# Moving the x1 turn and two q/k units into the projection, the norms into the MLP stage, and pair 0 through the stages of the other pairs

## What was changed

The turning (transposition) of x1 moves ahead of the projection of `o`, into banks 0 to 2, and x1 is normalised by GpSimd instead of VectorE. The first two q/k units run before the last three tiles of that projection, which now use the banks of the `JOBS` list. Both `norms_back` run in the MLP stage. Pair 0's Tanh and Arctan run in the MLP stage too, with its powers and those of pair 1 behind it; the powers of pairs 2 and 3 go into steps 2 and 4 of the score stage. The key mass of pair 0 is summed at the start of the score stage instead of in the MLP stage, and three down products instead of one come ahead of step 0. Regrouping of `turned`, `turn` and `moments` into halves is left out.

```diff
@@ -760,37 +760,40 @@
 
 
 
-        STEPS_AT = [[], [("logs", 0)], [("logs", 1)],
-                    [("logs", 2), ("set", SIG_ATAN), ("tanh", 0)],
-                    [("atan", 0), ("set", LN_EXP), ("logs", 3)],
-                    [("ln", 0), ("logs", 4)], [("exp", 0), ("logs", 5)], [("logs", 6)]]
-
-        ANGLES_AT = {-1: (1, "tanh"), 1: (2, "tanh"), 3: (3, "tanh"), 5: (1, "atan"), 7: (2, "atan"), 9: (3, "atan")}
-
-        POWERS = [(1, "ln"), (1, "exp"), (2, "ln"), (3, "ln"), (2, "exp"), (3, "exp")]
-        MASS_AT = {0: 1, 1: 2, 3: 3}
-        RSTD2_AT = 2
-        BACK_AT = 1
-        K_AT = {1: (4, 5), 2: (6, 7)}
-        MASS_U_AT = {5: 0, 6: 1}
+        LOGS_AT = {1: 0, 2: 1, 3: 2, 4: 3, 5: 4, 6: 5, 7: 6}
+        POWERS_AT = {2: 2, 4: 3}
+
+        ANGLES_AT = {0: (0, "tanh"), 1: (1, "tanh"), 3: (2, "tanh"), 4: (3, "tanh"),
+                     6: (0, "atan"), 7: (1, "atan"), 8: (2, "atan"), 9: (3, "atan")}
+
+        POWERS = [(0, "ln"), (0, "exp"), (1, "ln"), (1, "exp")]
+        MASS_AT = {1: 1, 3: 2, 5: 3}
+        RSTD2_AT = 3
+        BACK_AT = {1: 0, 3: 1}
+        K_AT = {1: (0, 1), 2: (2, 3), 3: (4, 5), 4: (6, 7)}
         OUT_ON_DVE = {0, 1}
         LAST_AT = 3
+        QK_FIRST = 2
+        XT_BANKS = {"x1T": (0, 1, 2), "x2T": (2, 3, 0)}
         V_AT = {4: 0, 5: 1, 6: 2, 7: 3}
-        DOWN_AT = {-1: (0,), 0: (1,), 1: (2,), 2: (3,), 3: (4,), 4: (5,)}
+        DOWN_AT = {-1: (0, 1, 2), 1: (3,), 2: (4,), 3: (5,)}
         JOBS = []
-        for s in range(-1, G + 2):
...
-            if 0 < s <= G:
+            if s > 0:
                 JOBS.append(("out", s - 1, 0, o_ready, G, s - 1))
             if s > 1:
                 JOBS.append(("oT", s - 2, 0, oT_ready, G, s - 2))
             JOBS += [("down", t, -1, y_ready, NR, t) for t in DOWN_AT.get(s, ())]
             if s in V_AT:
                 JOBS.append(("v", V_AT[s], 1, v_ready, 4, V_AT[s]))
-        JOBS += [("x1T", n, 2, x1T_ready, 3, n) for n in range(3)]
-        JOBS += [("qk", u, 2, raw_ready, 8, u) for u in range(8)]
-        JOBS += [("x2T", n, 0, x2T_ready, 3, n) for n in range(3)]
+        JOBS += [("out", G - 1, 0, o_ready, G, G - 1), ("oT", G - 2, 0, oT_ready, G, G - 2)]
+        JOBS += [("proj", t, 0, h2_ready, NR, t) for t in range(LAST_AT)]
+        JOBS.append(("oT", G - 1, 0, oT_ready, G, G - 1))
+        JOBS += [("qk", u, 2, raw_ready, 8, u) for u in range(QK_FIRST)]
+        JOBS += [("proj", t, 0, h2_ready, NR, t) for t in range(LAST_AT, NR)]
+        JOBS += [("qk", u, 2, raw_ready, 8, u) for u in range(QK_FIRST, 8)]
...
@@ -900,21 +903,34 @@
                 pool.tensor_tensor(h_bias[:], h_bias[:], w.out_bias[:].unsqueeze(1).to_broadcast([P, NR, C]), ALU.add
                                    ).then_inc(hb_ready, 1)
 
+            def normalise1(g):
+
+                pool.wait_ge(mv1_ready, g + 1)
+                pool.wait_ge(rstd1_ready, g + 1)
+                for t in range(NR):
+                    pool.tensor_scalar(x1[:, t, :], h_in[:, t, :], mv1[:, t, 0:1], rstd1[:, t:t + 1],
+                                       ALU.subtract, ALU.mult).then_inc(x1_ready, 1)
+
             def body(it, before, now):
+                if 0 in now:
+                    scale_values(it, 0)
                 for s in range(G):
-                    if 0 in now and s in MASS_AT:
+                    if 0 in now and s == 3:
                         scale_values(it, MASS_AT[s])
-                    if 0 in now and s == 4:
-                        add_bias(it)
+                    if 2 in now and s == 4:
+                        normalise1(it + 2)
+                    if 0 in now and s == 5:
+                        scale_values(it, MASS_AT[s])
                     if 1 in now and s:
                         difference(it + 1, s - 1)
+                    if 0 in now and s == 1:
+                        scale_values(it, MASS_AT[s])
+                    if 0 in now and s == 6:
+                        add_bias(it)
                 if 1 in now:
                     difference(it + 1, G - 1)
                 for u in range(4 if 2 in now else 0):
                     q_heads(it + 2, u)
-
-                if 1 in now:
-                    scale_values(it + 1, 0)
@@ -1011,19 +1027,16 @@
                 if now == {2}:
                     act.preload_act_table_set(LN_EXP)
                 for s in range(G):
-                    if 0 in now and s not in OUT_ON_DVE:
+                    if 0 in now and s not in OUT_ON_DVE and s not in POWERS_AT:
                         weighted_out(it, s)
-                    if s == 2 and 2 in now:
+                    if s == 3 and 2 in now:
                         rstd(rstd1, mv1, mv1_ready, it + 2, rstd1_ready, rstd_order(it, 1))
-                    for step, n in STEPS_AT[s] if 1 in now else ():
-                        if step == "logs":
-                            logs(it + 1, n)
-                        elif step == "set":
-                            act.preload_act_table_set(n)
-                        elif step in ("tanh", "atan"):
-                            angle(it + 1, n, step)
-                        else:
-                            power(it + 1, n, step)
+                    if 1 in now and s in LOGS_AT:
+                        logs(it + 1, LOGS_AT[s])
+                    if 0 in now and s in POWERS_AT:
+                        power(it, POWERS_AT[s], "ln")
+                        weighted_out(it, s)
+                        power(it, POWERS_AT[s], "exp")
                     if 0 in now and s > 1:
                         out_turned(it, s - 2)
                 if 1 in now:
...
@@ -1183,19 +1201,25 @@
                     dve.wait_ge(hb_ready, it + 1)
                     if 0 in before:
                         dve.wait_ge(stored, 32 * it)
-                dve.tensor_tensor(h2[:, t, :], bank(t % 4, C), h_bias[:, t, :], ALU.add).then_inc(h2_ready, 1)
+                dve.tensor_tensor(h2[:, t, :], bank(4 + NUMBER["proj", t] % 4, C), h_bias[:, t, :], ALU.add).then_inc(h2_ready, 1)
 
             def body(it, before, now):
                 out_, score, proj = 0 in now, 1 in now, 2 in now
                 down = -1 in now
-                for t in DOWN_AT[-1] if down else ():
+                for t in (0, 1) if down else ():
                     result(it - 1, t)
+                if out_:
+                    key_mass(it, 0)
+                if down:
+                    result(it - 1, 2)
                 if proj:
                     if not out_:
                         moments1(it + 2)
                 for s in range(G):
                     if out_ and s in OUT_ON_DVE:
                         weighted_out(it, s)
+                    if proj and out_ and s == 2:
+                        moments1(it + 2)
                     if score:
                         clip(it + 1, s, 0)
                     if out_ and s:
@@ -1208,31 +1232,27 @@
                         result(it - 1, t)
                     if score and s in V_AT:
                         values(it + 1, V_AT[s])
-                    if proj and out_ and s == 1:
-                        moments1(it + 2)
-                    if proj and s == 6:
-                        normalise(x1, h_in, mv1, rstd1, mv1_ready, rstd1_ready, it + 2, x1_ready)
+                if proj:
+                    turned_high(x1T, "x1T", x1_tr, x1_high, it + 2)
                 if out_:
                     head_out(it, G - 1)
-                    for t in range(NR):
-                        residual(it, t, before)
                 if proj:
-                    turned(x1T, x1T_lo, "x1T", x1_tr, x1_high, x1T_ready, it + 2)
+                    turned_low(x1T, x1T_lo, "x1T", x1_high, x1T_ready, it + 2)
                 if out_:
-                    moments2(it)
+                    for tiles in (range(LAST_AT), range(LAST_AT, NR)):
+                        for t in tiles:
+                            residual(it, t, before)
+                        dve.wait_ge(h2_ready, NR * it + tiles[-1] + 1)
+                        stats_of(h2, tiles)
+                    means(mv2, mv2_ready)
                     normalise(x2, h2, mv2, rstd2, mv2_ready, rstd2_ready, it, x2_ready)
-                if proj:
-                    for u in range(4):
-                        qk_unit(it + 2, u)
-                if out_:
-                    turned(x2T, x2T_lo, "x2T", x2_tr, x2_high, x2T_ready, it)
+                    turned_high(x2T, "x2T", x2_tr, x2_high, it)
+                    turned_low(x2T, x2T_lo, "x2T", x2_high, x2T_ready, it)
                 for u in range(UNITS):
                     if out_:
                         mlp_unit(it, u)
                     for n in K_AT.get(u, ()) if proj else ():
                         qk_unit(it + 2, n)
-                    if score and u in MASS_U_AT:
-                        key_mass_of(it + 1, 0, MASS_U_AT[u])
 
             iterate(dve, body)
 
...
@@ -1271,12 +1289,15 @@
```

(125 more changed lines are left out.)

## What the kernel has to compute

```python
q, k = l2norm(heads(q)), l2norm(heads(k))          # 16 heads of 16
cos = einsum('bhsd,bhtd->bhst', q, k)
g = arccos(clip(cos, -1 + 1e-7, 1 - 1e-7))
a = (1 + g) ** (-3.2)
n_r, n_c = sum(a, -1), sum(a, -2)                  # key mass: n_c
p = a / n_r[..., None] / n_c[..., None, :]
p = p / sum(p, -1, keepdims=True)
h = h + merge(p @ v) @ w_out.T + b_out
x = layernorm(h)
h = h + (silu(x @ wg.T) * (x @ wu.T)) @ wd.T       # 256 -> 768 -> 256
```

## Baseline

| what | value |
| --- | --- |
| median of 3 runs (lowest to highest) | 1024.8 us (1023.74 to 1031.48) |
| the profiled execution | 1024.9 us, span 1022.5 us |
| one turn, table load to table load after the MLP (356.35 to 452.15 us) | 95.8 us |
| busy: TensorE / VectorE / ScalarE / GpSimd | 80% / 63% / 65% / 34% |
| chain that ended last: ScalarE / TensorE / VectorE | 31% / 27% / 17% |

### Its profile

How to read it: one execution, slowest core, us unless ns; L and a number is a source line. 1 busy time by engine, 2 the same in 40 slices (tenths; PEclk the granted TensorE clock), 3 DMA queues, 4 the chain that set the end, 5 groups by cost and what they waited for, 6 DMA issues and landing times.

```text
span 1022.5 us, 17258 instructions
## 1 busy us (share of the span) xinstructions
PE 814.7 (80%) x6962; PEld 657.5 (64%) x6962; DVE 648.0 (63%) x1464; ACT 668.4 (65%) x753; POOL 349.9 (34%) x256
## 2 busy tenths in 40 slices
PE   4979552666378988898899888888988898787797
PEld 3844221555266966786678677766966786586696
DVE  0565643463576687678767777776687677665552
ACT  0212120499996799689778977896799688767210
POOL 3032331256165037205620642265037204700100
PEclk9989765777579999999999999999999998998989
DMA  9730001101001000200100010001000000100000
GB/s 298 280 107 0 1 10 34 62 1 31 1 2 36 28 1 28 63 1 4 56 32 1 28 32 32 2 28 38 26 2 27 32 1 2 46 13 1 28 1 26
DMA packets 23309, 36.84 MB, mean 36 GB/s; under 512 B 1424, under 2 KB 20496, under 8 KB 23104
## 3 DMA queue, kind: packets, MB, share of 16 engines
q1 hardware_dynamic: 21344, 29.40, 8.5%
q0 software_dynamic: 1888, 6.36, 2.0%
HBM read 30.05 MB, written 10.75 MB: 40 GB/s over the span
## 4 chain that ended last, share of the span: by engine, by line
ACT 31%; PE 27%; DVE 17%; issue 4%; POOL 2%; DVEq 1%; DMA 0%; SPq 0%; ACTq 0%
PE ps L1335 11%; ACT scores L990 7%; ACT scores L993 5%; PE ps L1299 5%; DVE key_mass L1149 5%; ACT scores L944 4%; ACT ln_one_plus_cos L943 4%; ACT scores L974 3%; PE ps L1348 3%; PE ps L1390 2%; ACT scores L977 2%; POOL scores L887 2%; DVE stats L1063 2%; ACT L1022 2%; PE ps L1284 1%
## 5 line engine op out<-in xcount | busy, mean ns | idle before, releaser
L887 POOL TENSOR_TENSOR scores<-ln_one_plus_cos,scores 82x1312 f32<-82x1312 f32 x64 | 190.6, 2989 | 58.3 <-ACT scores L944 58.3
L1348 PE MATMUL ps<-w_down,hidden 128*128 128x256 f32 x576 | 148.4, 412 | 22.8 <-DVE h L1140 22.5
L880 POOL TENSOR_TENSOR v_weighted<-v_weighted 82x256 f32<-82x256 f32 x64 | 39.1, 611 | 330.8 <-DVE v_weighted L1152 330.8
L1348 PEld LDWEIGHTS ps<-w_down,hidden 128*128 128x128 f32 x576 | 114.8, 206 | 44.8 <-DVE h L1140 25.0
L1115 DVE TENSOR_SCALAR scores<-ps 82x656 f32<-82x656 f32 x128 | 104.8, 828 | 28.1 <-PE ps L1270 28.1
L1149 DVE TENSOR_REDUCE key_mass<-scores 82x16 f32<-82x1312 f32 x64 | 95.3, 1489 | 21.4 <-ACT scores L993 21.4
L1335 PE MATMUL ps<-x2T,w_gate_up 128*128 128x328 f32 x384 | 93.3, 324 | 7.2 <-DVE sigmoid L1131 4.0
L1335 PE MATMUL ps<-x2T_lo,w_gate_up 128*128 128x328 f32 x384 | 90.7, 318 | 5.8 <-DVE x2T_lo L1093 5.8
L1335 PE MATMUL ps<-x2T,w_gate_up_lo 128*128 128x328 f32 x384 | 90.3, 316 | 0.0
L984 ACT ACTIVATE sigmoid<-ps 128x328 f32<-128x328 f32 x96 | 42.1, 439 | 72.3 <-PE ps L1335 72.0
L1131 DVE TENSOR_TENSOR sigmoid<-ps,sigmoid 128x328 f32<-128x328 f32 x96 | 47.1, 491 | 65.8 <-ACT sigmoid L984 65.8
(11 more groups left out here) (189 smaller groups left out, 1689.0 us busy)
## 6 DMA issues: line engine op xcount, KB each, us to landing
h_in<-tokens SPq DMA_DIRECT2D x8, 640.0 KB, 4.4
h_bias<-tokens SPq DMA_DIRECT2D x8, 640.0 KB, 4.4
out<-h SPq DMA_DIRECT2D x8, 640.0 KB, 3.3
tokens<-in_txt SPq DMA_DIRECT2D x1, 4928.0 KB, 36.7
patches<-in_patches SPq DMA_DIRECT2D x1, 2304.0 KB, 23.7
patches<-in_patches SPq DMA_DIRECT2D x1, 1536.0 KB, 17.0
h_in<-tokens SPq DMA_DIRECT2D x8, 128.0 KB, 4.3
h_bias<-tokens SPq DMA_DIRECT2D x8, 128.0 KB, 4.3
```

The lines of the kernel that those rows point to most:

```text
L887: pool.tensor_tensor(sc[0:S, s, :], lnp[0:S, s % 2, :], sc[0:S, s, :], ALU.subtract).then_inc(x_ready, 1)
L1348: last = pe.matmul(bank(b, C), hid[:, k, ROWS[t]:ROWS[t] + P], w.d[:, k, :], start=(k == 0), stop=(k == HK - 1))
```

## On the chip

Change in run time: +10.3%.

| what | before | after |
| --- | --- | --- |
| median | 1024.8 us (5 runs) | 1131.7 us (5 runs) |
| ratio to before, 95% interval | | 1.1027 (1.0984 to 1.1069) |
| profiled execution, its time / its span | 1024.9 / 1022.5 us | 1137.4 / 1135.4 us |
| one full turn of the loop (mean of 5, from the table load ahead of the MLP stage to the next) | 95.8 us | 109.1 us |
| of one turn: MLP stage / score stage / projection | 26.5 / 47.7 / 21.7 us | 29.6 / 60.2 / 19.3 us |

The forecast was 1006 us, in 985 to 1030 us. The change cost 107 us. The profiled execution after the change is 6 us above its median, and the two spans differ by 112.9 us: five full turns give 5 x 13.3 = 66.7 us, the first turn with an output 15.7 us, the last two that score or weigh 10.3 and 10.5 us, the filling of the pipeline ahead of them 11.5 us, the tokenizer 0.6 us, and the tail gives 2.4 us back.

A forecast was written before the change was run, and what follows sets the result against it. ScalarE was taken to bound the score stage, with VectorE nearly bounding it after the change. Per turn, -7.3 + 5.5 of new stalls and -1 net of projection and MLP gave about -2.8 us, times seven turns: 1006 us, range 985 to 1030.

The forecast's parts named there:

- new stalls of 5.5 us a turn: Start of score stage: ScalarE stands 2 to 3 us before the first logs, 2 to 3 more for sample 2's copy.
- 7.3 us of ScalarE work taken out: Score stage: pair 0's two table loads, tanh and arctan leave ScalarE, 7.3 us less per turn.
- the late key mass and first scores hold every later clip: Score stage: VectorE, not ScalarE, sets it; turn grows 1.5 us, 1036 us; slower by over 1% had 0.16.
- VectorE's busy time: Score stage: VectorE's work makes about 40 us of some 47, so it nearly bounds the stage itself.
- the early turn of x1 brings the gate/up products 2 to 3 us sooner: Projection: x1's early turn and two q/k units fill ScalarE's 6.8 us wait; gate/up starts 2 to 3 us sooner.
- the MLP stage would give back 1 to 2 us: MLP stage: the longer angle work takes back 1 to 2 us of the earlier gate/up start.
- the gain times seven turns: Whole loop: about 2.8 us saved a turn, times seven turns, gives -19 us.

## Looking back

### Why the prediction was wrong

**The main cause.** In the changed kernel the weighted products of all four pairs of samples wait for values that are scaled by a key mass just summed, four times in each turn, and everything behind them waits along. The score buffer holds a sample's powers until its weighted product has read them, and the next group's clip of that sample writes over them; so TensorE takes the weighted product of a sample ahead of the new scores. The loop is: clip, key mass (3.4 us for a pair), GpSimd's scaling, weighted product, scores, next clip. Before the change pair 1's key mass was summed two steps ahead of its use, those of pairs 2 and 3 three steps, and pair 0's in the MLP stage. After it those of pairs 1 to 3 stand one step ahead and pair 0's right ahead of its product, and TensorE waits 12.7 us a turn for scaled values, ScalarE 14.2 us for the weighted products. The score stage went from 47.7 to 60.2 us. With pair 0 and the powers scheduled as before and everything else of the change kept the kernel took 1036.6 us, so this half costs 95 of the 107 us. With the reductions halved in length (5.5 us a turn less work) it took 1095.8 us in place of 1131.7 us. With the powers taken out of the stage and the key masses of pairs 1 to 3 put back to steps 0, 1 and 3 it took 1088.8 us, and TensorE's waits fell from 12.7 to 2.4 us a turn. So 43 of the 95 us lie in the short distance of these three pairs, the powers inside the stage and GpSimd's order, which that edit changed along. The other 52 us lie in what that kernel kept, pair 0's late powers and key mass among it; by which path was not isolated (see what stays open).

**A second bound beside it.** GpSimd normalises x1 (7.25 us) between its scalings of pairs 2 and 3, and is free for pair 3 at most 0.45 us before the key mass is there. With halved reductions, and with filler products, pair 3's scaling waited for GpSimd's own work and not for the key mass. The kernels with 1036.6 and 1088.8 us take this scaling ahead of x1 as well. No run moved only this scaling, or only x1 back to VectorE in the changed kernel, so what this order costs was not measured.

**Where it failed.** The forecast had new stalls of 5.5 us a turn against 7.3 us of ScalarE work taken out. Most of the 7.3 us did go (ScalarE is busy 5.3 us less in the stage, with 46.15 to 40.83 us). The 5.5 us was the failed term: ScalarE's idle time in the score stage rose by 17.9 us, from 1.5 to 19.4 us. The term looked at pair 0's key mass at the head of the stage only, and there it was nearly right: ScalarE stands 3.3 + 1.7 us ahead of the first two samples' logs and 0.2 us ahead of the first copy, 5.2 us in all. The rest comes in the later steps, ahead of the copies of later weighted products. The new steps of the other three key masses stood in the diff and were not priced. I named "the late key mass and first scores hold every later clip" as the strongest rival, the right direction, but gave it 1.5 us a turn, where the turn grew by 13.3 us. VectorE's busy time (40 us, as estimated: 40.44 us) was no bound either in a stage of 60.2 us; what counts is the way round the loop, not the sum on one engine.

**Moving the key masses alone does not mend it.** One step earlier, with the powers of pairs 2 and 3 still in steps 2 and 4, gave 1146.0 us: VectorE then waits for ScalarE, 2.3 us at a time. By the traces the powers inside the stage and the key masses behind them cost together.

**The projection.** That the early turn of x1 brings the gate/up products 2 to 3 us sooner was right: the projection stage fell from 21.7 to 19.3 us. That the MLP stage would give back 1 to 2 us was too low; it grew by 3.1 us. With only six angles in it, but both norms' products, it was 28.2 us in place of 26.5 us, so about half of the growth comes with the norms and the q/k units that moved with them, and about half with two more angles.

**The filling.** I took the gain times seven turns and no cost outside full turns. The x1 half costs 13.3 us in the filling of the pipeline (90.7 against 77.4 us), more than its 12 us in the whole time. This half is the early turn of x1, its normalisation on GpSimd, the two early q/k units and both norms in the MLP stage. Part of this is that in the first iteration nothing hides GpSimd's 7.25 us for x1, for which VectorE needs 2.0 us.

**The clock.** With filler products ahead of the waits the granted clock of the score stage rose from 0.83 to 0.92 of full speed, which is between TensorE's levels of 1.2 and 2.4 GHz as a mean, and a turn stayed at 109.1 us. So the low clock behind the waits does not explain the loss by itself. Nor is it free: behind pair 3's wait, in the chain that ended last, 32 weighted products took 1.32 us and 16 score products 1.33 us (granted clock 0.50), behind pair 1's wait 0.77 and 0.73 us (1.00). Added up over the chain of that turn I estimate some 7 us at the low clock beyond the same products at the full one. How much of this a faster clock would give back stays open, as the filler only moved the slow stretch and GpSimd's x1 holds pair 3 in any case.

**What stays open.** With all powers ahead of the stage the kernel is still 52 us above the one with pair 0 as before, and its score stage, 54.3 us, still 6.7 us above the one before the change. Its trace shows the first weighted product 8 us later behind the table load, and 7.10 us in which ScalarE waits behind GpSimd's work for x1. With x1 on VectorE that kernel got slower, not faster (1109.1 us). How the 52 us divide between them was not isolated.

### What to carry to other kernels

When work moves in a software pipeline, count for each product how many steps lie between its making and its use, before and after, and walk every ring of engines that this closes. An engine can lose 5 us of work in a stage that it bounds, and the stage can still grow by 12 us. Look at every place that the diff moves, not only at the one it names.

### What the runs showed of the hardware

A VectorE instruction can be held while GpSimd works in SBUF. In the kernel with all powers ahead and x1 on VectorE, of VectorE's six normalising instructions (SBUF to SBUF), of 0.40 us each as a rule, the first took 6.04 us and ended with GpSimd's instruction, the second 3.03 us and ended with the next one:

```profile
534.87 6.04 DVE L1112 TENSOR_SCALAR h_in<-h_in,mv,rstd 128x256 f32<-128x256 f32 x1
```

```profile
540.83 3.03 DVE L1112 TENSOR_SCALAR h_in<-h_in,mv,rstd 128x256 f32<-128x256 f32 x1
```

The longest of them in that run was 6.2 us. Not every instruction is held: the clips, which read PSUM, took 0.83 us beside the same work of GpSimd, and in the changed kernel a key mass reduction, also from SBUF to SBUF, took its usual 1.50 us at 542.06 us while GpSimd's difference ran from 541.61 to 544.56 us. GpSimd's own instructions kept their time (3.00, 3.41 and 2.99 us above). The Trainium skill, GPSIMD Engine Reference, section Specifications, says that GpSimd's SBUF interfaces are "Shared with VectorE", with contention for some of VectorE's instructions only; the trace agrees, and shows that VectorE's instruction is held until one of GpSimd's ends, here the first even over the border between two of them at 537.35 us.

The same six normalising instructions take GpSimd 7.25 us, over three times the 2.0 to 2.1 us that VectorE needs when GpSimd leaves it alone.

A table load costs ScalarE 1.28 us and hardly anything beside it. In the kernel before the change the Ln before it starts at 475.87 us with 1.29 us, the load follows at 477.18 us, and the Tanh at 478.47 us. The Trainium skill, ScalarE: Activation LUTs, section What ACT_TABLE_LOAD costs, adds a drain of some 1380 ns to each switch; this trace does not show it, and the measurement decides.
